# Attention on one core: the order of a cycle's first exponential and the side jobs' reads on ScalarE

## What was changed

In every cycle that has scores, ScalarE takes the exponential of the first score tile (h = 0) before it reads the side jobs of that cycle; before, it came after them. The exponentials of h = 1, 2 and 3 stay where they were. The orders of the other engines, the buffers and the semaphores are untouched.

```diff
                 for cycle in range(FIRST, LAST):
                     quad, c = cycle // NU, cycle % NU
+                    if 0 <= cycle < CYCLES:
+                        exp(QH * cycle)
                     for s, u, step in project_steps(cycle):
                         if step == S_X:
                             modulate(s, u)
...
                     for h in range(QH):
-                        if 0 <= cycle < CYCLES:
+                        if 0 <= cycle < CYCLES and h:
                             exp(QH * cycle + h)
```

## The computation

```python
# layer 0: latent attention, 16 heads, q and k of 8 wide
c_kv = x @ W_dkv.T
attn = jnp.einsum('bhtl,bsl->bhts', q_lat, c_kv) / math.sqrt(hs)
attn = jnp.where(causal_mask[None, None], -jnp.inf, attn)
attn = jax.nn.softmax(attn, axis=-1)
ctx = jnp.einsum('bhts,bsl->bhtl', attn, c_kv)
...
# layer 1: the same shape of attention, with rotated q and k
q = _rope(q, cos, sin); k = _rope(k, cos, sin)
scores = jnp.einsum('bhqd,bhkd->bhqk', q, k)
scores = jnp.where(causal, -jnp.inf, scores)
weights = jax.nn.softmax(scores / jnp.sqrt(jnp.float32(dh)), axis=-1)
out = jnp.einsum('bhqk,bhkd->bhqd', weights, v)
```

## Where the time went without the edit

| what | before |
| --- | --- |
| time, median of 3 runs | 1651.45 us |
| profiled execution: its own time | 1646.62 us |
| profiled execution: its span | 1644.8 us |
| TensorE (PE) busy | 1362.5 us (83%) |
| VectorE (DVE) busy | 1292.2 us (79%) |
| ScalarE (ACT) busy | 909.2 us (55%) |
| GpSimd (POOL) busy | 512.5 us (31%) |
| 250 to 500 us: PE, DVE, ACT busy | 231.16, 205.62, 174.45 us |
| 500 to 750 us: PE, DVE, ACT busy | 225.09, 197.65, 173.37 us |
| 750 to 1000 us: PE, DVE, ACT busy | 234.81, 191.81, 174.95 us |

### Its profile

The page is one execution under the profiler, slowest core; times in us unless marked ns, Lnnn a source line. Parts: engine busy times, 40 slices in busy tenths (PEclk is TensorE's granted clock), DMA queues, the critical chain, the costliest instruction groups (busy, mean ns, idle before and its releaser), DMA issues. The chain is left out here.

```text
span 1644.8 us, 44833 instructions
## 1 busy us (share of the span) xinstructions
PE 1362.5 (83%) x18054; PEld 674.3 (41%) x18054; DVE 1292.2 (79%) x4158; ACT 909.2 (55%) x1702; POOL 512.5 (31%) x955
## 2 busy tenths in 40 slices
PE   4689999999899988989999999998544766777657
PEld 3323333334333333333343333333223555566656
DVE  1388887786897788789776876883489999999986
ACT  2137777667767766766776676777341322333213
POOL 3314334544544644444442243223300000000000
PEclk9569999899999999999999999999776766777668
DMA  5434114112201320220141023110000000000000
GB/s 152 144 124 145 56 35 145 37 51 85 93 31 37 132 66 30 88 88 31 39 137 59 31 88 98 49 31 1 1 1 3 3 10 10 10 10 3 11 10 16
DMA packets 76461, 90.16 MB, mean 55 GB/s; under 512 B 9165, under 2 KB 56598, under 8 KB 75806
## 3 DMA queue, kind: packets, MB, share of 16 engines
q1 hardware_dynamic: 71786, 84.86, 16.2%
q10 hardware_dynamic: 4468, 2.43, 0.5%
HBM read 46.62 MB, written 39.86 MB: 53 GB/s over the span
## 5 line engine op out<-in xcount | busy, mean ns | idle before, releaser
L1120 ACT ACTIVATE probs<-psum 128x512 f32<-128x512 f32 x1152 | 613.6, 603 | 231.0 <-PE psum L1366 229.6
L957 DVE TENSOR_REDUCE neg_two<-psum 128x2 f32<-128x1024 f32 (+3 forms) x480 | 499.6, 1078 | 104.8 <-PE psum L1327 100.5
L1366 PE MATMUL psum<-qop,kop 112*128 112x512 bf16 (+7 forms) x1536 | 367.4, 334 | 29.1 <-ACT probs L1120 27.7
L880 POOL TENSOR_SCALAR_AFFINE_SELECT probs<-probs 128x256 f32<-128x256 f32 (+1 forms) x640 | 228.5, 364 | 346.1 <-ACT probs L1120 329.0
L1386 PE MATMUL psum<-probs,vop 128*32 128x512 f32 (+3 forms) x3072 | 316.4, 507 | 10.5 <-ACT out_sb L1127 4.5
L957 DVE TENSOR_REDUCE neg_max<-psum 128x2 f32<-128x768 f32 (+3 forms) x224 | 194.7, 914 | 99.5 <-PE psum L1327 98.5
L1327 PE MATMUL psum<-kop,qop 48*128 48x512 bf16 (+3 forms) x1536 | 233.6, 343 | 4.8 <-DVE neg_two L957 2.6
L1366 PEld LDWEIGHTS psum<-qop,kop 112*128 112x128 bf16 (+1 forms) x1536 | 110.7, 98 | 247.6 <-ACT probs L1120 132.1
L2174 PE MATMUL psum<-x_wts,x_hot_a 64*64 64x16 f16 x7168 | 99.6, 194 | 104.5 <-issue 86.6
L1315 PE MATMUL psum<-mask_a,ident 128*128 128x128 bf16 x1024 | 115.4, 227 | 31.6 <-DMA kop<-k_products 12.5
L2174 PEld LDWEIGHTS psum<-x_wts,x_hot_a 64*64 64x64 f16 x7168 | 93.9, 144 | 112.8 <-issue 93.2
(11 more groups left out here) (234 smaller groups left out, 1654.2 us busy)
## 6 DMA issues: line engine op xcount, KB each, us to landing
q_products<-p_parts SPq DMA_DIRECT2D x28, 384.0 KB, 3.4
k_products<-p_parts SPq DMA_DIRECT2D x28, 384.0 KB, 3.7
qop<-q_products SPq DMA_DIRECT2D x64, 144.0 KB
kop<-k_products SPq DMA_DIRECT2D x62, 144.0 KB
qop<-q_products SPq DMA_DIRECT2D x64, 96.0 KB
kop<-k_products SPq DMA_DIRECT2D x62, 96.0 KB
q_products<-p_parts SPq DMA_DIRECT2D x14, 256.0 KB, 3.1
k_products<-p_parts SPq DMA_DIRECT2D x14, 256.0 KB, 3.9
```

Source lines behind the costliest of these rows:

```text
L880: nc.gpsimd.affine_select(out=block_of, in_=block_of, compare_op=ALU.is_ge, fill=0.0, base=0, pattern=[[0, block_of.shape[1]], [1, P]], ch ...
L957: ins = nc.vector.tensor_reduce(dst, ring_pair(job)[:, :, at:at + len(pairs) * w] .rearrange("p b (i k) -> p b i k", k=w), AX.X, ALU.max, ...
L1120: nc.scalar.activation(probs[:, n % PBUF, :], score[n % SCORES], ACT.Exp, scale=float(DH) ** -0.5).then_inc(exped, 1)
L1366: last = nc.tensor.matmul(score[n % SCORES][:, at:at + wide], kop[quad % OPS][rows, place(h), key * P:(key + 1) * P], qop[quad % OPS][rows ...
```

## Timing with the edit

The edit cost 1.3% of the run time.

The changed kernel takes 1674.22 us, the median of 4 runs (1667.29 to 1677.84), against 1650.37 us for 4 runs of the kernel before beside it. The ratio is 1.0131 with a 95% interval of 1.0096 to 1.0166, so it is slower by about 22 us; the two medians themselves differ by 23.9 us. The profiled execution took 1670.74 us, with a span of 1669.0 us, 24.2 us over the span of before. All of the table's engines are busy for as long as they were (PE 1361.1 us now, 1362.5 before), so the time went into waits.

A forecast was written before the change was run, and what follows sets the result against it. TensorE was taken to set the attention stage's pace, so its waits for ScalarE decide. Losses of 5.6 + 10 + 7 = 23 us, taken as 18 us, gave 1669 us, range 1654 to 1681.

The forecast's parts named there:

- The main cause: Attention cycles where VectorE's job follows ScalarE's: the first form needs the ScalarE job's bank, read later, and waits 0.7 to 1.4 us.
- The size of the loss: Attention cycles with both jobs: 4 at 1.4 us, about 10 at 1.0 us, 10 at 0.7 us, 23 us in all.
- the third kind: Attention cycles with a maxima job behind ScalarE's: first form starts after 1.5 us, not 0.79; 0.7 us each, 7 in all.
- The gain: Attention cycles with one side job: the fourth score's wait moves to the second form, leaving 0 to 0.1 us gained each.
- the last one: Attention stage: from 23 us of loss to 18, for operand load waits absorbing some and single-job cycles giving back little.
- The way to the other side: Attention stage: earlier reads, short form waits, about 10 of 25 us score waits gone, about 1642 us; faster by over 0.5%: 0.07.

## Looking back

### Why the prediction was right, and where it was off

The forecast was 1669 us, slower, and 1674.22 us was measured, within the stated range.

- **The main cause** is the one it named. A form is a tile of a later quad's scores, and TensorE computes two in each cycle, into a ring of two PSUM slots that it shares with the side jobs; a job waits until the one two before it has been read. Where a side job of VectorE follows one of ScalarE, the first form of the cycle needs the slot of ScalarE's job, and the exponential now stands ahead of that job's read. The first form then waits 0.96 or 1.38 us, in 23 of the 24 cycles that have both jobs. These 24 cycles are longer by 21.8 us together, in a span that is longer by 24.2. With the exponential moved in such cycles only, the time is 1.0112 times that of before [1.0071, 1.0152]; with it moved in all others only, it is 1.0023 times [0.9999, 1.0047], which is hardly told apart from no change; the whole change gives 1.0131 [1.0096, 1.0166]. With the output transposes put ahead of ScalarE's job, so that the first form needs a bank that VectorE has read, the change costs 8.4 us (about 3 to 15) and not 23.9, though ScalarE works in the same order and reads as late. That order of the jobs costs 4.5 us by itself.
- **The size of the loss** was put at 1.4, 1.0 and 0.7 us for three kinds of cycle (a 1.02 us read with outputs, a 0.6 us read with outputs, a read with maxima), 23 us in all. Measured are 1.45, 1.03 and, in seven of the ten of the last kind, 0.76 us. The other three changed by -0.22, 0.03 and 0.53 us. The first of them stands where no forms are left, which the prediction's count of ten overlooked. In the other two the form's wait grew as in the seven, from 0.20 to 0.96 us, but the kernel before had run them at a granted clock of 0.86 and 0.95 and the changed one at 1.00. So the third kind cost 5.7 us in all, and not 7.
- **The gain** in cycles with one side job was said to move from the fourth score to the second form, with 0 to 0.1 us left in each. It did move: in one cycle the score's wait of 0.29 us became a form's wait of 0.30. Of 25.0 us of waits for exponentials, 15.3 are left.
- **What was overlooked** is a wait of the weighing matmuls. ScalarE now waits for the first score with a side job's result ready, so its chain of exponential, read, exponential and output copy ends later. TensorE waits for that copy 25 times and 10.1 us, before 13 times and 4.0 us. There are 52 cycles with one side job, leaving three out that an operand load or the missing forms set apart. In 23 of them the wait for the copy grew, and these are 5.7 us longer; the other 29 are 0.9 us shorter. All 52 cost 4.8 us, where the prediction had 0 to 0.1 us of gain in each.
- **The step that was sized wrongly** is the last one. From its sum of 23 us the prediction took 5 off, for waits for operand loads that would absorb some and for a small gain in the one-job cycles. Those load waits fell by 2.0 us only (12.5 to 10.5), and the cycles with one side job lost. The full 23 us would have given about 1674. That this meets the measured time is in part luck: the 24 cycles gave 21.8 us, and the others added and took away a few.
- **The way to the other side** (10 us of score waits gone and short form waits, so a faster kernel at 1642 us) did not come: the score waits did fall by 9.7 us, but the form waits were as long as reckoned.

The Trainium skill, Perfetto Trace Analysis, section Optimization Strategy, says that the same gap repeating on the engine that should be saturated can mean that there isn't enough PSUM for the next tile to be allocated. The trace agrees on the repeated gap: under the change TensorE shows the same gap of 0.96 or 1.38 us ahead of the first form in 23 of the 24 cycles with both jobs. No kernel here had a third slot in the ring, so whether more PSUM would have hidden the late read was not tried; another order of the two jobs took it away in the 14 cycles with outputs. In the cycles with the 1.02 us read, the lateness then showed as a wait of 0.52 us ahead of the second form.

### What to carry to other kernels

Before you move a read of a shared PSUM ring on an in-order engine, count which job takes the freed bank next, and how much of the pacing engine's work lies between. In a ring of two slots that is the job after the next. Here a late read cost 0.8 to 1.5 us in nearly all cycles with two side jobs, and about 0.2 us or less in nearly all cycles with one. A wait that goes away on the pacing engine is a gain only if nothing else behind the same engine now ends later, and here both the second form and the output copy did.

### What the runs showed of the hardware

TensorE's clock differs between executions in single cycles. In the kernel before and in the control (that kernel with the output transposes ahead), the same score waits 1.74 us for an exponential in the same cycle. The control's timeline of PE:

```profile
722.23 0.39 PE L1366 MATMUL psum<-qop,kop 112*128 112x384 bf16 x2 [1.74 <-ACT probs L1120]
722.46 0.39 PE L1315 MATMUL psum<-mask_a,ident 128*128 128x128 bf16 x4
...
724.31 1.03 PE L1366 MATMUL psum<-qop,kop 75*128 75x512 bf16 x2
725.14 0.63 PE L1315 MATMUL psum<-mask_a,ident 128*128 128x128 bf16 x4
```

The stretches of that wait and of the cycle behind it, the control first (us, busy time of PE, PEld, DVE, ACT, POOL, granted clock, DMA share, GB/s):

```profile
719.50:724.30 4.80, 3.06 (x26) 0.92 (x24) 2.88 (x4) 4.14 (x10) 4.72 (x12) 0.95 0.30 99
724.30:729.60 5.30, 5.30 (x34) 1.61 (x30) 2.72 (x4) 2.17 (x4) 3.74 (x7) 0.50 0.96 321
```

and the kernel before:

```profile
709.20:714.00 4.80, 3.06 (x30) 1.09 (x26) 2.89 (x3) 4.38 (x10) 4.72 (x11) 1.00 0.26 86
714.00:717.00 3.00, 3.00 (x35) 1.17 (x31) 2.21 (x5) 2.17 (x4) 3.00 (x5) 1.00 0.92 305
```

After the same wait the granted clock was 0.50, the 1.2 GHz level, in one execution, and 1.00, that is 2.4 GHz, in the other. The cycle took 2.36 us longer. The whole executions were granted 0.877 and 0.885. The eight matmuls of one linear layer job (128x128, f32) show it too: they took 1.89 us in one cycle of the kernel before and 1.39 us in another, and 1.16 us in the same two cycles of the changed kernel, where the granted clock was 1.00. Two cycles that are longer by 2.36 us are as much as the whole effect of the control (4.5 us), so single cycles of two traces are compared safely only where all cycles of a kind agree, as nearly all of those with both jobs did.
